# Expert blocks in groups of four, a later second product in the head, and normalisation steps on ScalarE

**Trace summary.** The page is one execution under the profiler, slowest core; times in us unless marked ns, Lnnn a source line. Parts: engine busy times, 40 slices in busy tenths (PEclk is TensorE's granted clock), DMA queues, the critical chain, the costliest instruction groups (busy, mean ns, idle before and its releaser), DMA issues. The chain is left out here.

```text
span 1690.5 us, 43876 instructions
## 1 busy us (share of the span) xinstructions
PE 1578.0 (93%) x19890; PEld 898.5 (53%) x19890; DVE 1203.1 (71%) x1410; ACT 586.2 (35%) x788; POOL 140.4 (8%) x64
## 2 busy tenths in 40 slices
PE   9899999998999999899999998999888889889996
PEld 3555555555555555565555556777621128833332
DVE  3689898977989988798989886555400018947777
ACT  3422222223222322232222223444478885400000
POOL 1000000000000000000000000000000000067763
PEclk9999999999999999999999999999999999999998
DMA  6333332255555565566565553999876632085551
GB/s 210 130 126 126 113 138 110 117 194 209 227 219 231 212 238 210 194 227 239 210 232 218 224 228 131 349 355 352 331 293 235 231 122 89 20 205 149 138 137 38
DMA packets 63432, 327.82 MB, mean 194 GB/s; under 512 B 17232, under 2 KB 19344, under 8 KB 29456
## 3 DMA queue, kind: packets, MB, share of 16 engines
q1 hardware_dynamic: 39984, 189.52, 33.8%
q10 hardware_dynamic: 23264, 135.49, 19.5%
HBM read 187.62 MB, written 137.36 MB: 192 GB/s over the span
## 5 line engine op out<-in xcount | busy, mean ns | idle before, releaser
L831 ACT ACTIVATE act_c<-slots,conv_b 128x512 f32<-128x512 f32 x512 | 352.6, 689 | 739.3 <-PE slots L547 739.3
L547 PEld LDWEIGHTS slots<-inv_w,inv_out 128*128 128x128 f32 x4096 | 500.3, 196 | 188.9 <-issue 179.6
L547 PE MATMUL slots<-inv_w,inv_out 128*128 128x128 f32 x4096 | 542.7, 287 | 4.8 <-DVE inv_out L721 4.8
L721 DVE STREAM_TRANSPOSE inv_out<-slots 128x1024 f32<-128x1024 f32 x256 | 304.1, 1226 | 103.3 <-PE slots L512 103.3
L697 DVE STREAM_TRANSPOSE turned_h<-slots 128x1024 f32<-128x1024 f32 x200 | 237.9, 1228 | 24.7 <-PE slots L445 24.2
L686 DVE STREAM_TRANSPOSE turned_w<-act_c 128x1024 f32<-128x1024 f32 x192 | 225.2, 1212 | 1.1 <-ACT act_c L831 1.1
L445 PE MATMUL slots<-turned_w,fwd_w 32*64 32x512 f32 x3200 | 197.9, 601 | 2.8 <-DVE turned_h L697 2.4
L1655 POOL TENSOR_TENSOR modes<-at_turned,modes 128x1024 f32<-128x1024 f32 x14 | 34.7, 2485 | 1495.8 <-DMA at_turned<-level_scratch 1480.7
L842 ACT ACTIVATE inv_out<-slots,b 128x1024 f32<-128x1024 f32 x128 | 135.7, 1111 | 20.8 <-PE slots L644 20.8
L703 DVE STREAM_TRANSPOSE modes<-slots 128x640 f32<-128x640 f32 x96 | 81.0, 846 | 79.8 <-PE slots L457 79.8
L457 PE MATMUL slots<-turned_h,fwd_h 64*64 64x320 f32 x1600 | 136.5, 453 | 1.3 <-DVE turned_h L697 1.3
(11 more groups left out here) (152 smaller groups left out, 1006.8 us busy)
## 6 DMA issues: line engine op xcount, KB each, us to landing
act_scratch<-act_c ACTq DMA_DIRECT2D x128, 1024.0 KB, 4.7
act_c<-act_scratch SPq DMA_DIRECT2D x128, 1024.0 KB, 4.9
mode_w<-in_sw_dram SPq DMA_DIRECT2D x20, 640.0 KB, 4.2
at_turned<-level_scratch SPq DMA_DIRECT2D x36, 256.0 KB, 4.1
at_ret_t<-level_scratch SPq DMA_DIRECT2D x34, 256.0 KB, 4.2
xin<-in_x_dram SPq DMA_DIRECT2D x4, 1024.0 KB, 8.1
at_straight<-level_scratch SPq DMA_DIRECT2D x16, 256.0 KB, 4.0
at_crossed<-level_scratch SPq DMA_DIRECT2D x16, 256.0 KB, 4.0
```

Of the source, the lines that this page charges most:

```text
L547: mm = nc.tensor.matmul(banks[:, p, at:at + 128], inv_out[:, t % 2, i, p, :, :, r].rearrange("p b o -> p (b o)"), inv_w[:, i, :], start=Fa ...
L721: nc.vector.transpose(dst, src).then_inc(inv_turned, 1)
L831: nc.scalar.activation(act_c[:, t % RING, :, p, :], banks[:, p, :].rearrange("p (i m) -> p i m", i=2), ACT.Gelu, bias=conv_b[:, l:l + 1]). ...
```

**Timings so far.**

- measured, median of three: 1693.5 us
- the profiled execution, its span: 1692.47 us, 1690.5 us
- PE, DVE, ACT, POOL busy: 1578.0, 1203.1, 586.2, 140.4 us
- 1500 to 1560 us (expert stage): PE, DVE, ACT, POOL busy: 59.94, 39.12, 2.08, 47.13 us
- weighing on DVE, half a block of 512 tokens: 0.685 us mean, 154 of them
- weighing on GpSimd, a block of 1024 tokens: 2.485 us mean in its largest group, 51 blocks
- three normalisation steps of a chunk on DVE beside the blocks: 2.82, 1.58 and 2.68 us
- the same three after the last block: 0.69 us each
- projection of a chunk on PE: 2.65 us
- expert stage, first spread and last gather: 1481.9 to about 1676.4 us

**Computes.**

```python
# h = tower(x): four spectral-convolution layers over 64 images of 64x64, 32 channels, then a head
h = gelu(x @ fc1_w + fc1_b)          # 32 -> 64 channels, every pixel
h = (h @ fc2_w + fc2_b)[..., 0]      # 64 -> 1
h = h + attention(layernorm(h))      # (64, 64, 64)
# then h + ffn(layernorm(h)), with
logits = einsum('bsd,ed->bse', x, gate_w)                  # 64 experts
top_logits, indices = top_k(logits, 6)
scores = softmax(top_logits)
xW = einsum('bsd,bskde->bske', x, lattice_weights[indices])
lattice_out = einsum('bske,bsk->bse', xW, scores)
proj = einsum('bsd,ed->bse', lattice_out, out_w) + out_b
y = x + proj
return (y - mean(y)) * rsqrt(var(y) + 1e-5) * ln_g + ln_b
```

**Patch.** In the head the second product is issued two images late instead of one, its input has three buffers instead of two, and the GELU of an image is cut into one bank (the shared one, first) and three banks instead of two and two. In the expert stage GpSimd weighs one block of four instead of two of five. PE spreads the three DVE blocks of a group of four one after the other, half by half, from three different 32-row groups of the selection and of the scores, where it used all 128 rows. The twelve instead of six weighed blocks have a buffer each. For the first three chunks the sum, the centring, the squares and the scaling of the normalisation are done by ACT, tile by tile (8 instructions of 64 columns each); DVE keeps the small steps, the addition, the gain and the last sum. The selection table is a quarter as long, and is loaded and rounded once.

```diff
-WB = 6
+WB = 12
...
-    select = np.zeros((2, EXPERTS, EXPERTS // 2, 2, D), f)
-    for e in range(EXPERTS):
-        select[:, e, e // 2, e % 2, :] = 1.0
+    select = np.zeros((4, 2, EXPERTS // 4, EB // 4, 2, D), f)
+    for e in range(EXPERTS // 4):
+        select[:, :, e, e // 2, e % 2, :] = 1.0
...
-        unit = inv_out[:].rearrange("p k i a b o r -> p k (i a b o r)").rearrange(
-            "p k (a n) -> p k a n", a=4)
+        unit = [inv_out[:, b].rearrange("p i a b o r -> p (i a b o r)").rearrange("p (a n) -> p a n", a=4)
+                for b in range(2)]
+        unit += [flat(xin[:, 0]).rearrange("p (a n) -> p a n", a=4)]
...
-        def first_parts(n):
-
-            return (0, 2) if n % 2 else (2, 0)
+        def unit_parts(n):
+
+            shared = slice(0, 1) if n % 2 else slice(3, 4)
+            own = slice(1, 4) if n % 2 else slice(0, 3)
+            return shared, own
...
-            for n in range(IMAGES + 1):
+            for n in range(IMAGES + 2):
...
-                if n > 0:
-                    i = (n - 1) % GROUP
-                    pe.wait_ge(unit_set, 2 * n)
-                    if i == 0 and n > 1:
-                        pe.wait_ge(front.rows_set, (n - 1) // GROUP)
+                if n > 1:
+                    done = n - 2
+                    i = done % GROUP
+                    pe.wait_ge(unit_set, 2 * done + 2)
+                    if i == 0 and done > 0:
+                        pe.wait_ge(front.rows_set, done // GROUP)
                     for a in range(4):
                         mm = nc.tensor.matmul(banks[a * 32:(a + 1) * 32, 7, :], w2_at[:, i * 32:i * 32 + 32],
-                                              unit[:, (n - 1) % 2, a, :], start=(i == 0), stop=(i == GROUP - 1),
+                                              unit[done % 3][:, a, :], start=(i == 0), stop=(i == GROUP - 1),
                                               skip_group_check=True)
...
-                if n >= 2:
-                    act.wait_ge(fc2_done, n - 1)
-                for a in first_parts(n):
-                    at = head_bank(n, a)
-                    nc.scalar.activation(unit[:, n % 2, a:a + 2, :], banks[:, at:at + 2, :],
-                                         ACT.Gelu, bias=b1[:, 0:1]).then_inc(unit_set, 1)
+                if n >= 3:
+                    act.wait_ge(fc2_done, n - 2)
+                for part in unit_parts(n):
+                    at = slice(head_bank(n, part.start), head_bank(n, part.stop))
+                    nc.scalar.activation(unit[n % 3][:, part, :], banks[:, at, :], ACT.Gelu,
+                                         bias=b1[:, 0:1]).then_inc(unit_set, 1)
...
+GROUP_OF = 4
...
-    return N % 5 in (1, 3)
+    return N % GROUP_OF == 1
...
+def expert_pairs():
+
+    pair_of = {}
+    for g in range(CHUNKS):
+        pairs = iter([EB // 4 * r + n for n in range(EB // 4) for r in range(4)])
+        for pool in (False, True):
+            for N in range(g * EB, (g + 1) * EB):
+                if on_pool(N) == pool:
+                    pair_of[N] = next(pairs)
+    return pair_of
...
-            def spread_block(N):
-
-                i, g, n = DVE_BLOCKS.index(N), N // EB, N % EB
-                for half in range(2):
-                    if i >= PB:
-
-                        pe.wait_ge(weigh, 2 * (i - PB) + half + 1)
-                    at = g * SLOT + half * 512
-                    nc.tensor.matmul(slots[:, i % PB, half * 512:(half + 1) * 512],
-                                     select[:, n * 128:(n + 1) * 128], halves_t[:, at:at + 512],
-                                     start=True, stop=True).then_inc(spread, 1)
+            def spread_half(N, half):
+
+                i, g = DVE_BLOCKS.index(N), N // EB
+                if i >= PB:
+
+                    pe.wait_ge(weigh, 2 * (i - PB) + half + 1)
+                at, r = g * SLOT + half * 512, PAIR_OF[N] // (EB // 4)
+                rows = slice(r * 32, (r + 1) * 32)
+                nc.tensor.matmul(slots[:, i % PB, half * 512:(half + 1) * 512],
+                                 select[rows, PAIR_OF[N] % (EB // 4), :], halves_t[rows, at:at + 512],
+                                 start=True, stop=True).then_inc(spread[half], 1)
...
-            for N in DVE_BLOCKS[0:2]:
-                spread_block(N)
+            def spread_group(q):
+
+                for half in range(2):
+                    for N in range(q * GROUP_OF, min((q + 1) * GROUP_OF, BLOCKS)):
+                        if not on_pool(N):
+                            spread_half(N, half)
+
+            spread_group(0)
             for N in range(BLOCKS):
-                if not on_pool(N) and DVE_BLOCKS.index(N) + 2 < len(DVE_BLOCKS):
-                    spread_block(DVE_BLOCKS[DVE_BLOCKS.index(N) + 2])
+                if N % GROUP_OF == 0:
+                    spread_group(N // GROUP_OF + 1)
                 gather(N)
-                if N % EB == 3 and N > EB:
+                if N % EB == 5 and N > EB:
                     project(N // EB - 1)
...
-                dve.wait_ge(spread, 2 * i + half + 1)
+                dve.wait_ge(spread[half], i + 1)
...
+            def finish_beside(g, step):
+
+                o, stats, res = centred_o, stats_o[:], result[:, g % 2]
+                if step == 0:
+                    finish(g, 0)
+                elif step == 1:
+                    dve.wait_ge(o_summed, g + 1)
+                    nc.vector.tensor_scalar(stats[:, 1, :], stats[:, 0, :], -1.0 / D, None,
+                                            ALU.mult).then_inc(o_mean, 1)
+                elif step == 2:
+                    dve.wait_ge(o_squared, g + 1)
+                    nc.vector.tensor_scalar(stats[:, 1, :], stats[:, 0, :], 1.0 / D, EPS, ALU.mult,
+                                            ALU.add).then_inc(o_variance, 1)
+                elif step == 3:
+                    dve.wait_ge(o_root, g + 1)
+                    invert_root(nc, link, stats)
+                    dve.sem_inc(o_inverse, 1)
+                elif step == 4:
+                    dve.wait_ge(o_scaled, g + 1)
+                    finish(g, 7)
+                else:
+                    finish(g, 8)
...
-                if g > 0 and n >= 8 and n % 2 == 0 and n // 2 - 4 < 9:
-                    finish(g - 1, n // 2 - 4)
+                if g > 0 and n >= 8 and n % 4 == 0:
+                    finish_beside(g - 1, n // 4 - 2)
...
+                if g < CHUNKS - 1:
+                    act.wait_ge(added, g + 1)
+                    for t in range(CT):
+                        last = nc.scalar.activation(squares[:, 2, t], shifted_y[:, g % 2, t], ACT.Copy,
+                                                    accum_out=stats_o[:, 0, t:t + 1])
+                    last.then_inc(o_summed, 1)
+                    act.wait_ge(o_mean, g + 1)
+                    for t in range(CT):
+                        last = nc.scalar.activation(centred_o[:, t], shifted_y[:, g % 2, t], ACT.Identity,
+                                                    bias=stats_o[:, 1, t:t + 1])
+                    last.then_inc(o_centred, 1)
+                    act.wait_ge(o_centred, g + 1)
+                    for t in range(CT):
+                        last = nc.scalar.activation(squares[:, 2, t], centred_o[:, t], ACT.Square,
+                                                    accum_out=stats_o[:, 0, t:t + 1])
+                    last.then_inc(o_squared, 1)
...
```

More of the change, by code:

```diff
@@ L914 @@
 ROWS_RING = 6
+GROUP_OF = 4
 def on_pool(N):
-    return N % 5 in (1, 3)
+    return N % GROUP_OF == 1
 POOL_BLOCKS = [N for N in range(BLOCKS) if on_pool(N)]
 DVE_BLOCKS = [N for N in range(BLOCKS) if not on_pool(N)]
+def expert_pairs():
[7 more added lines that the diff above has]
+    return pair_of
+PAIR_OF = expert_pairs()
 def transformer(nc, slots, ident, front, h_dram, level_dram, gate_t, lattice, out_wt, out_b, ln_g, ln_b, k_select, out):
@@ L964, in transformer @@
         sums = sb("ex_sums", [128, 2, CT])
-        halves = sb("ex_halves", [128, 2, CT, 2, EXPERTS])
+        halves = sb("ex_halves", [128, 2, CT, 4, 2, EXPERTS // 4])
+        more = sb("ex_weighted", [128, 4, SLOT])
+        weighted += [more[:, b, :] for b in range(4)]
+        weighted += [flat(halves[:, b]) for b in range(2)]
         halves_t = sb("ex_halves_t", [128, TOKENS], F32R)
-        select = sb("ex_select", [128, EB * 128], F32R)
-        select_raw = sb("ex_select_raw", [128, 2, SLOT])
+        select = sb("ex_select", [128, EB // 4, 128], F32R)
+        select_raw = sb("ex_select_raw", [128, SLOT])
         mixed = flat(qkv[:])[:, 0:CHUNKS * 512].rearrange("p (g n) -> p g n", n=512)
@@ L977, in transformer @@
         zeroed = sem("ex_zeroed")
-        select_in = [sem(f"ex_select_in{b}") for b in range(2)]
+        select_in = sem("ex_select_in")
         select_set = sem("ex_select_set")
@@ L993, in transformer @@
         moved = {"dve": sem("at_moved_dve"), "act": sem("at_moved_act")}
```

(64 more changed lines are left out.)

**Predicted.** The prediction took a ring between PE and ACT to bind the head and PE to bind the expert stage: 1693.5 - 16 (head) - 31 (expert stage) = 1646 us, rounded, range 1632 to 1664.

**Effect.** The kernel now needs 3.6% less time.

The kernel took 1636.78 us with the change (median of four, 1630.54 to 1640.14) against 1696.8 us before in the same comparison (median of four; the 1693.5 us above are the median of three of these): a ratio of 0.9643, 95% interval 0.9596 to 0.969, about 60 us less. The profiled execution has a span of 1633.9 us, 56.6 us under that of before.

The account below looks back on a forecast made before the run.

Parts of the forecast that it names:

- Both stages lie on the path, and their gains add: Head and expert stage both lie on the path from first to last instruction; savings of 16 and 31 us were summed.
- a ring in which PE and ACT wait for each other: Head: 2.45 us an image; freeing one bank first lets it fall to ACT's own 2.12 to 2.2, 16 us off.
- The late second product never waits.: Head: with one bank freed first, the second product, issued late, never waits; part of the 16 us.
- PE binds, four gathers and one spread phase are 4.4 us: Expert stage: gathers 3.45 us plus spreads about 0.9; 32 groups take 141 us instead of 172, 31 us less.
- Three spreads on separate row groups run side by side: Expert stage: spread phase about 0.9 us with both switches; without overlap about 5.0 us a group, time near 1664 us.
- I call that even: Expert stage: DVE's normalisation pieces shrink as work goes to ACT, but what remains adds to the loop; no net change.
- PE and DVE taking turns: Expert stage, strongest way to end slower: without overlap a group costs 8.4 us, the kernel 1760; slower had chance 0.03.

**Why the prediction held, and which steps of it missed.**

The kernel went from 1696.8 to 1636.8 us, a ratio of 0.9643 (0.9596 to 0.969). The prediction was 1646 us. The main cause is how PE visits the spreads, the matmuls that copy score rows over the partitions, in the expert stage, which went from 194.0 to 159.2 us. Before, PE left the gathers for one block's spreads 77 times, each time 0.66 us until the next gather and 0.15 us on the way to the spreads; now it does so 32 times, for three blocks each, at the same price. With the spreads issued block by block again, and all else as changed, the kernel took 1700.4 us, 63.7 us more, of which about 24 us are a lower granted clock (0.88 over the stage, 0.98 with the change). With the spreads grouped but from one row group, so that they don't overlap, it took 1656.7 us: fewer visits and overlapping spreads each carry a part. The second cause is in the head, 157.0 to 134.0 us, where ACT frees the shared bank first.

**Both stages lie on the path, and their gains add.** Right. With the head alone put back the kernel took 1658.9 us, 22.1 us more, and the expert stage stayed at 159.5 us (159.2 with the whole change).

**The head: a ring in which PE and ACT wait for each other falls to ACT's own time, 16 us off.** The mechanism was right, the size was not: 23.0 us, 157.0 to 134.0. The term that was mis-sized is ACT's own time for an image, put at about 2.2 us. It came from the durations of GELU instructions (1.11 us each, two an image), but each starts before the one in front has ended: the head's 134.0 us are 2.09 us an image with start and end, and in steady state 2.04. The Trainium skill, page "ScalarE: Activation LUTs", section "What ACT_TABLE_LOAD costs", says that back-to-back ACTIVATEs overlap by about 93 ns. The trace agrees: one bank takes 0.69 and three banks 1.53 us, 2.22 in sum, and ACT was busy for only 131.3 us in 64 images, 2.05 each.

**"The late second product never waits."** True, but not what frees the ring. With the second product late and GELU in two and two banks the kernel took 1660.7 us, and the head was at 156.9 us, as before. With one bank first and the second product one image late it took 1641.6 us, the head 142.0 us. So in the traces one bank first is worth 15.0 us by itself, and the late product 8.0 us more once the bank is out of the way, and nothing without it. The 8.0 us stand in one trace of each kernel; the measured times have overlapping intervals.

**The expert stage: PE binds, four gathers and one spread phase are 4.4 us, 31 us off.** Right in kind, 0.15 us too long: a group takes 4.25 us, 32 times 0.15 being 5 us, and the stage lost 34.8 us. The spread phase was put at 0.9 us with both switches and is 0.66 + 0.15 = 0.81. But DVE is nearly as full: six halves in 3.68 us and 0.57 us from its last half to its next one, 4.25 us as well. In steady state PE has no idle time; in groups with a normalisation piece it waits for DVE, 0.59 us in one that takes 5.69 us.

**Three spreads on separate row groups run side by side.** Right. Six spreads and the switch took 0.66 us; from the same row group they took 1.58 us, and the kernel 1656.7 us, 19.9 more. The prediction had put this failure at 5.0 us a group and 1664 us, 18 us above its own forecast; a group took 5.17 us. The Trainium skill, page "TensorE: Matmul & The Clock Gate", section "Part 3: Packing small matmuls — row/col tiling", says that matmuls of at most 32 rows, each in a row group of its own, run at once, their starts about 4 ns apart. The trace agrees: six of them show 0.73 us, as two of 128 rows did.

**DVE's normalisation pieces: "I call that even."** It came out about even, 21.7 us of the stage beside the steady state before (194.0 less 172.3) and 23.2 after (159.2 less 136), but only because ACT takes the wide steps. With all of them on DVE the kernel took 1656.0 us, 19.2 more, and DVE bound the stage in the stretches with steps (18.66 us busy of 20, PE 16.23). Of the stage's 22.2 us more, 10.7 are PE's idle time; the other 11.5 are PE's busy time at a clock of 0.92 instead of 0.98. As DVE waits only 0.57 us in a group, this move was needed to keep the gain of the grouping, and the prediction gave it no price of its own.

**PE and DVE taking turns, 8.4 us a group and 1760 us, as the way to end slower.** It did not happen: DVE waits 0.57 us in a group of 4.25 and PE not at all in steady state. The price was also added up wrongly: 32 groups at 8.4 instead of 4.4 us are 128 us over 1646, about 1774 us. I named the twelve buffers as what speaks against it; no run had fewer, so their share wasn't tried.

**What the sum left out.** It summed 47 us; the stages gave 57.8, of which the head has 7.0 and the expert stage 3.8 more than was put down. The rest of the trace differs too, in stages for which the sum had nothing: 4.2 us less up to the head, and 5.3 us more in the attention stage (96.7 us instead of 91.4) at a granted clock of 0.93 instead of 1.00. That stage is not slower with the new head as such: two further kernels with the new head had it at 91.6 us and 1.00, two at 94.2 us and 0.96, the one with the old head at 94.1 us and 0.96, and the one with the late product and two and two banks at 96.7 us and 0.93. These are single traces, and whether the clock goes by the kernel or by the execution stays open: four runs of the changed kernel took 1630.5 to 1640.1 us at a mean clock of 0.988 to 0.992.

**What to carry to other kernels.**

Count how often PE changes between two kinds of matmul, not only what it computes: 45 visits fewer, at 0.81 us each, come to 36 us, and the expert stage lost 34.8; small contractions placed in different row groups let the larger visit cost the same. Where two engines hand PSUM banks to each other, free the one bank that the other side waits for first; a deeper buffer off that ring gives nothing until the ring is cut. When an engine off the path gets nearly full (here DVE, which waits 0.57 us in 4.25), move its side work away in the same change, or the gain goes back.

**What the runs showed of the hardware that I had not expected.**

PE's granted clock fell to half its level in stretches in which its rows show little or no idle time. With the whole change, in the attention stage:

```profile
1383.00:1388.00 5.00, 4.41 (x39) 4.10 (x38) 4.72 (x11) 2.02 (x3) 0.00 (x0) 1.00 0.00 0
1388.00:1393.00 5.00, 5.00 (x32) 4.93 (x31) 4.35 (x9) 0.00 (x0) 0.00 (x0) 0.71 0.00 0
1393.00:1398.00 5.00, 5.00 (x17) 4.56 (x17) 3.08 (x9) 1.42 (x3) 0.00 (x0) 0.50 0.00 0
1398.00:1403.00 5.00, 5.00 (x26) 4.75 (x26) 4.61 (x9) 0.80 (x2) 0.00 (x0) 0.50 0.01 2
```

0.50 is the 1.2 GHz level, 1.00 the 2.4 GHz level. Before it fell, PE was busy for 4.41 of 5 us with short matmuls; the same instructions before the change kept 1.00. With the spreads issued block by block the clock was at 0.72 over 20 us in which PE was busy for all 20, and at 0.88 over the expert stage, about 24 us more lost to it than with the grouping; its ten runs had a mean clock of 0.972 to 0.981, the four of the change 0.988 to 0.992. The visits alone don't decide it: before the change there were 77 of them and the stage had 0.97, and with the visits grouped but all normalisation on DVE it had 0.92. What tips it wasn't tried.

A step of DVE with 512 columns and two inputs in SBUF took 0.69 us when GpSimd was idle. When it started inside a block of GpSimd, it ended about 0.55 us after that block, whenever it had begun. Before the change the three steps of 2.82, 1.58 and 2.68 us ended 0.54, 0.55 and 0.55 us after the block that they had started in; two of them, with that block of GpSimd:

```profile
1549.45 2.36 POOL L1655 TENSOR_TENSOR at_qkv<-at_turned,modes 128x1024 f32<-128x1024 f32 x1
1549.53 2.82 DVE L1415 TENSOR_TENSOR modes<-modes,ex_stats_o 128x512 f32<-128x512 f32 x1
...
1562.29 2.41 POOL L1655 TENSOR_TENSOR modes<-at_straight,modes 128x1024 f32<-128x1024 f32 x1 [1.83 <-PE slots L1190]
1562.57 2.68 DVE L1426 TENSOR_TENSOR modes<-modes,ex_stats_o 128x512 f32<-128x512 f32 x1
```

With GpSimd on one block of four and the steps on DVE, the centring and the squares of the first chunk started while GpSimd was idle and took 0.68 us each; the gain started at 1526.18, inside a block from 1525.72 to 1528.13, and took 2.50 us. The weighing, which reads one input from PSUM, took 0.68 to 0.69 us beside GpSimd as well. So it is the moment of its start, beside GpSimd's blocks, that sets the length of such a step.
